# Sharing the last loads, adds and stores of a routed feed-forward kernel among SyncE, ScalarE, GpSimd and VectorE

## The chip, the cores and the metric

The kernel runs on one core of a Trainium2 chip. The metric is the device time of one execution in microseconds (us); lower is better.

## The reference

The program is one transformer layer on `x` of 4 sequences x 256 tokens x 128 features in float32:

```python
x = x + xattn(layernorm(x), ctx, ctx)        # 16 heads of 8, alibi bias, softmax
h = layernorm(x)
probs = softmax(h @ gate_w + gate_b)         # 8 experts
top_w, top_idx = top_k(probs, 2); top_w /= sum(top_w)
out_e = (silu(h @ w1[e]) * (h @ w3[e])) @ w2[e]
x = x + sum over the 2 chosen e of top_w * out_e
```

What matters here is the last line: each of the 1024 tokens has two chosen experts, so the output is its residual plus two weighted results.

## The kernel before

The attention runs sequence by sequence. While it runs, each token is routed, and its normalised row (with weight, target row and token number) is written by GpSimd's indirect stores into a DRAM table `slots`, sorted by expert. The feed-forward part then works through 23 tiles of 128 slots (SLOT_TILES). For a tile t, SyncE loads the rows `xs` and the expert's up weights, TensorE transposes (line 684), multiplies by w1 and w3 (line 694) and by w2 (line 727), ScalarE takes the silu (line 899), VectorE multiplies (line 1424) and weighs the result into `y[:, t]` (`result`, line 1430). For the first 21 tiles (STORED) GpSimd sends y by an indirect store to the DRAM buffer `results`, two rows for each token next to each other (line 1054, semaphore y_out). The last 2 tiles (DIRECT) do not go through DRAM: VectorE compares token numbers (`match`, line 1437) and TensorE adds those tiles onto the residual in two PSUM banks, `sums_ps` (`add_results`, line 713, semaphore sums_done); it is done at 190.3 us.

The tail is where the change lies. `results` is loaded back in four pieces of 256 tokens: 256 KB each, 2 KB for each partition. SyncE waits until all 21 indirect stores have landed (line 429) and issues the four loads into `y_all` (line 431, semaphores y_in[0] to y_in[3]). VectorE, for each piece in turn, adds the two results of a token (line 1471, called the first add or sum; both inputs in SBUF, through `link`, which waits for it), then adds the bank of `sums_ps` (line 1475, the own add; one input in PSUM) into `y_sum`, and raises y_summed. SyncE waits for y_summed and stores the piece, 128 KB, to `out` (line 434), then waits for all four stores (line 435). Each engine works through its own instructions in the order written; the wait of one holds all that stand behind it on that engine. `y_sum` is a part of the SBUF tensor `tokens`, and is named so in the profile.

ScalarE issues one DMA at the start (line 784) and none later; its last work is the silu of tile 22. GpSimd's last work is the indirect store of tile 20. SyncE's and ScalarE's DMAs go through two different queues (q1 and q10 in the profile).

Of the kernel before, what the change touches and what calls it, by code (L numbers as in the profile page):

```python
# [35 lines left out]
P = 128  # L36
BATCH, SEQ, D = 4, 256, 128
HEADS, HEAD_DIM = 16, 8
EXPERTS, FFN, TOP_K = 8, 512, 2
EPS = 1e-5  # L40

TILES = BATCH * SEQ // P
TPB = SEQ // P
# [11 lines left out]
TOKENS = BATCH * SEQ  # L55
# [12 lines left out]
STORED = SLOT_TILES - DIRECT  # L68
UP_BUFFERS = 6
UP_ROWS = D * 2 * FFN // SEQ  # L70
ROUNDS = tuple((TPB * b, TPB * (b + 1)) for b in range(BATCH))
NEVER = 3e38
def constants():

# [39 lines left out]
def build(nc, x, ctx_in, gate_w, gate_b, w2, up_w, consts, route, every_token, out, slots, results):  # L114
    F32, F32R, BF16 = mybir.dt.float32, mybir.dt.float32r, mybir.dt.bfloat16
    I32 = mybir.dt.int32
    ALU, ACT, AX = mybir.AluOpType, mybir.ActivationFunctionType, mybir.AxisListType
    ds = bass.ds

    with ExitStack() as stack:  # L120
# [3 lines left out]
        def sem(name):  # L124
            return stack.enter_context(nc.semaphore(name))
# [59 lines left out]
        limits = sb("limits", [P, 3])  # L185
        place = sb("place", [P, len(ROUNDS), TPB + 1, EXPERTS])
        own_place = sb("own_place", [P, TILES, EXPERTS])
# [23 lines left out]
        y_all = sb("y_all", [P, TILES, TOP_K, D])  # L211
        y_sum = x_norm
# [25 lines left out]
        def round_logits(r):  # L238

            lo, hi = ROUNDS[r]  # L240
            bank = banks[:, 1] if r == BATCH - 2 else misc
            return bank[:, SEQ:SEQ + (hi - lo) * EXPERTS].rearrange("p (t e) -> p t e", e=EXPERTS)

        def round_ranks(r):

            lo, hi = ROUNDS[r]
            bank = banks[:, 0] if r == BATCH - 2 else misc
# [30 lines left out]
        y_out = sem("y_out")  # L278
        tokens_in = sem("tokens_in")
        results_zeroed = sem("results_zeroed")  # L280
        y_in = [sem(f"y_in{i}") for i in range(TILES // TPB)]
        out_sem = sem("out_sem")
# [47 lines left out]
        down_done = sem("down_done")  # L330
        y_done = sem("y_done")
        y_summed = sem("y_summed")
        hits_ready = sem("hits_ready")
        sums_done = sem("sums_done")

        def after(n):

# [7 lines left out]
        @block.sync  # L345
        def _(sp):
            tiled = lambda a: a.rearrange("(n p) d -> p n d", p=P)
            sp.dma_start(x_in[:, 0:TPB], tiled(x)[:, 0:TPB]).then_inc(first_in, 16)
            sp.dma_start(k_in[:], tiled(ctx_in)[:, 0:TPB]).then_inc(k_loaded, 16)
            sp.dma_start(x_in[:, TPB:], tiled(x)[:, TPB:]).then_inc(rest_in, 16)  # L350
            sp.dma_start(gate_sb[:], gate_w).then_inc(gate_in, 16)
            sp.dma_start(bias_sb[:], gate_b.partition_broadcast(P)).then_inc(gate_in, 16)

            def load_keys(b):
                sp.wait_ge(k_nat_ready, b)
                sp.wait_ge(v_ready, b)
                sp.dma_start(k_in[:], tiled(ctx_in)[:, ds(TPB * b, TPB)]).then_inc(k_loaded, 16)

            sp.dma_start(rc[:], route).then_inc(route_in, 16)

            def fill_pads(experts):

                for e in experts:
                    sp.dma_start(slots[e * TOKENS:(e + 1) * TOKENS, :]
                                 .rearrange("(n p) c -> p n c", p=P),
                                 pads[:, e:e + 1].broadcast_to([P, TOKENS // SLOTS, ROW]))\
                        .then_inc(pads_in, 16)

            def copy_x(b):

                sp.wait_ge(x_norm_ready, b + 1)
                ts = slice(TPB * b, TPB * (b + 1))
                sp.dma_start(xm[:, ts, 1, 0:D], xm[:, ts, 0, 0:D]).then_inc(x_copied[b], 16)

            load_keys(1)
            load_keys(2)
            sp.wait_ge(pads_ready, 1)
            fill_pads(range(EXPERTS))
            sp.dma_start(slots[EXPERTS * TOKENS:, :].rearrange("(n p) c -> p n c", p=P),
                         pads[:, EXPERTS:]).then_inc(pads_in, 16)  # L380
            load_keys(3)
            copy_x(0)
            for e in range(EXPERTS):
                sp.dma_start(w_down[:, e * FFN:(e + 1) * FFN].rearrange("p (j d) -> p j d", d=D),
                             w2.rearrange("(n p) d -> p n d", p=P)[:, e * FT:(e + 1) * FT])\
                    .then_inc(w_in, 16)
            sp.dma_start(token_no[:], every_token.partition_broadcast(P)).then_inc(tokens_in, 16)
            sp.dma_start(results[0:TOP_K * TOKENS, :].rearrange("(p r) d -> p r d", p=P),
                         zeros[:, 0:D].unsqueeze(1).broadcast_to([P, TOP_K * TOKENS // P, D]))\
                .then_inc(results_zeroed, 16)  # L390

            copy_x(1)
            copy_x(2)

            def load_slots(tiles):

                for t in tiles:
                    first = sp.value_load(tile_row[0:1, t:t + 1], min_val=0,
                                          max_val=SLOT_ROWS - SLOTS)
                    sp.dma_start(xs[:, t, :], slots[ds(first, SLOTS), :]).then_inc(xs_in[t], 16)  # L400

            def load_up(t):

                if t >= UP_BUFFERS:
                    sp.wait_ge(up_done, t - UP_BUFFERS + 1)
                first = sp.value_load(tile_weights[0:1, t:t + 1], min_val=0,
                                      max_val=(EXPERTS - 1) * UP_ROWS)
                sp.dma_start(w_up[t % UP_BUFFERS][:], up_w[ds(first, UP_ROWS), :]
                             .rearrange("(p a) c -> p (a c)", p=P))\
                    .then_inc(up_in[t % UP_BUFFERS], 16)  # L410

            sp.wait_ge(rows_ready, 1)
            load_up(0)
            sp.wait_ge(slots_out[0], 16 * TOP_K * SEEN // P)
            load_slots([0])
            load_up(1)
            load_slots(range(1, EARLY))
            for t in range(2, EARLY):
                load_up(t)
            sp.wait_ge(rows_ready, 2)  # L420
            sp.wait_ge(slots_out[1], 16 * TOP_K * SEQ // P)
            for t in range(EARLY, SLOT_TILES):
                load_slots([t])
                load_up(t)


            parts = results[0:TOP_K * TOKENS, :].rearrange("(p t k) d -> p t k d", p=P, k=TOP_K)
            pieces = [slice(i * TPB, (i + 1) * TPB) for i in range(TILES // TPB)]
            sp.wait_ge(y_out, 16 * STORED)
            for i, ts in enumerate(pieces):  # L430
                sp.dma_start(y_all[:, ts], parts[:, ts]).then_inc(y_in[i], 16)
            for i, ts in enumerate(pieces):
                sp.wait_ge(y_summed, i + 1)
                sp.dma_start(tiled(out)[:, ts], y_sum[:, ts]).then_inc(out_sem, 16)
            sp.wait_ge(out_sem, 16 * len(pieces))


# [1 line left out]
        def _(pe):  # L439
# [96 lines left out]
            def turn_x(r, bank):  # L536

                lo, hi = ROUNDS[r]
                for t in range(lo, hi):
# [4 lines left out]
            def gate(r):  # L544

                lo, hi = ROUNDS[r]
                for t in range(lo, hi):
# [5 lines left out]
            def rank(r):  # L553

                lo, hi = ROUNDS[r]
                ranks = round_ranks(r)
# [223 lines left out]
        def _(act):  # L780
# [142 lines left out]
            for t in range(EARLY, SLOT_TILES):  # L923
                silu_gate(t)
                if t + 1 < SLOT_TILES:
                    keep_slots(t + 1)


        @block.gpsimd
        def _(pool):  # L930
# [121 lines left out]
            for t in range(STORED):  # L1052
                pool.wait_ge(y_done, t + 1)
                nc.gpsimd.indirect_dma_start(  # L1054
                    out=results, out_offset=bass.IndirectOffsetOnAxis(
                        xs[:, t, TARGET_COL:TARGET_COL + 1].bitcast(I32), 0),
                    in_=y[:, t, :], in_offset=None).then_inc(y_out, 16)


        @block.vector  # L1060
        def _(dve):
# [5 lines left out]
            def link(ins):  # L1067

                steps[0] += 1
                ins.then_inc(dve_chain, 1)  # L1070
                dve.wait_ge(dve_chain, steps[0])
# [23 lines left out]
            nc.vector.memset(nothing[:], 0.0)  # L1095
            nc.vector.memset(limits[:, 0:1], -NEVER / 2)
            nc.vector.memset(limits[:, 1:2], 1.0)
# [143 lines left out]
            def choose(r):  # L1241
# [4 lines left out]
                for t in range(lo, hi):  # L1246
# [5 lines left out]
                    .then_inc(logits_shifted, 1)  # L1252
                link(nc.vector.memset(top[:, ts, TOP_K:], NEVER))
                for t in range(lo, hi):
# [212 lines left out]

            for i in range(TILES // TPB):
                ts = slice(i * TPB, (i + 1) * TPB)
                dve.wait_ge(y_in[i], 16)  # L1470
                link(nc.vector.tensor_tensor(y_sum[:, ts], y_all[:, ts, 0], y_all[:, ts, 1],
                                             ALU.add))
                dve.wait_ge(sums_done, i // 2 + 1)
                own = sums_ps[i // 2].rearrange("p (t d) -> p t d", d=D)
                nc.vector.tensor_tensor(y_sum[:, ts], own[:, i % 2 * TPB:(i % 2 + 1) * TPB],
                                        y_sum[:, ts], ALU.add)\
                    .then_inc(y_summed, 1)
# [28 lines left out]
```

## Time and profile before

| | |
|---|---|
| median of 3 runs | 196.92 us (195.86 to 198.69) |
| profiled execution, its own time | 196.57 us |
| span of its trace | 194.8 us |
| mean granted TensorE clock | 0.977 of full |
| last indirect store landed | 185.36 us |
| last add of VectorE ended | 192.51 us |

Times inside the trace count from the span's start. PE is TensorE's matmul, PEld its weight load, DVE VectorE, ACT ScalarE, POOL GpSimd, SP SyncE; SPq, ACTq and POOLq are their queues of instructions that issue DMAs. A busy time is that of an engine's instructions, without waits. A DMA's time to landing counts from the start of its issue to its semaphore.

### The profile page before, as it was taken

How to read it: one execution, taken by the hardware profiler on the slowest of the kernel's cores; microseconds unless marked ns; L12 is line 12 of the kernel's file. 1: busy time of each engine (PE TensorE's matmuls, PEld its weight loads, DVE VectorE, ACT ScalarE, POOL GpSimd, SP SyncE). 2: the span in 40 equal slices, each digit the busy share in tenths (PEclk: the TensorE clock that was granted, in tenths of full speed). 3: DMA queues.
4: the chain of work that ended last, by engine and by line, in shares of the span. 5: the costliest groups of instructions: out<-in, count | busy, mean ns of one | idle time of the engine just before them, and what ended most of it. 6: DMA issues, size and time to landing. Idle time of an engine off the chain costs nothing.

```text
span 194.8 us, 4807 instructions
## 1 busy us (share of the span) xinstructions
PE 177.7 (91%) x1673; PEld 161.1 (83%) x1673; DVE 107.8 (55%) x382; ACT 70.2 (36%) x127; POOL 59.7 (31%) x85
## 2 busy tenths in 40 slices
PE   7798999998999979999999399899999999999980
PEld 7675988887898858988789288796899999999980
DVE  3888655566577864777567484331333343335534
ACT  2452545356334643345530253131233323322300
POOL 1455001054100675003715425133033323332400
PEclk9999999999999999999999859999999999999997
DMA  5211000599999998000100556899898768810064
GB/s 192 79 30 28 4 0 0 154 169 203 197 186 158 282 284 252 2 3 0 57 30 28 135 152 171 269 277 282 285 286 247 243 227 251 240 62 27 30 198 125
DMA packets 28695, 28.47 MB, mean 146 GB/s; under 512 B 2224, under 2 KB 24368, under 8 KB 28672
## 3 DMA queue, kind: packets, MB, share of 16 engines
q1 hardware_dynamic: 27344, 25.26, 51.6%
q0 software_dynamic: 1184, 2.45, 3.6%
q10 hardware_dynamic: 144, 0.46, 0.6%
q8 instruction: 14, 0.23, 0.5%
q14 instruction: 9, 0.07, 0.1%
HBM read 18.98 MB, written 8.78 MB: 143 GB/s over the span
## 4 chain that ended last, share of the span: by engine, by line
PE 64%; DVE 14%; DMA 9%; issue 5%; SPq 3%; POOL 3%; POOLq 0%; DVEq 0%
PE banks L694 18%; PE banks L727 9%; PE banks L521 6%; PE banks L455 6%; PE banks L525 5%; PE banks L523 5%; PE banks L481 5%; PE banks L448 3%; DVE neg_max L1146 3%; DMA y_all<-results 2%; DMA w_up<-in_up 2%; DMA slots<-xm,place_i 2%; PE banks L532 2%; POOL slots L998 2%; DVE bn L1080 1%
## 5 line engine op out<-in xcount | busy, mean ns | idle before, releaser
L694 PE MATMUL banks<-xst,w_up 128*128 128x128 f32 x368 | 46.2, 280 | 2.7 <-DMA w_up<-in_up 1.0
L694 PEld LDWEIGHTS banks<-xst,w_up 128*128 128x128 f32 x368 | 43.9, 196 | 3.8 <-issue 2.6
L807 ACT ACTIVATE probs<-banks 128x768 f32<-128x768 f32 x32 | 25.7, 811 | 27.5 <-PE banks L488 27.4
L1424 DVE TENSOR_TENSOR hid<-silu,banks 128x512 f32<-128x512 f32 x23 | 15.8, 688 | 33.5 <-PE banks L694 33.5
L1054 POOL DMA_INDIRECT results<-y,xs x21 | 20.7, 985 | 43.0 <-DVE y L1430 43.0
L899 ACT ACTIVATE silu<-banks 128x512 f32<-128x512 f32 x23 | 13.7, 597 | 36.0 <-PE banks L694 36.0
L521 PE MATMUL banks<-v_nat,probs 128*128 128x128 f32 x128 | 26.3, 287 | 0.0
L1144 DVE TENSOR_REDUCE neg_max<-banks 128x2 f32<-128x256 f32 x32 | 13.5, 423 | 21.8 <-PE banks L473 21.7
L727 PE MATMUL banks<-w_down,hid 128*128 x184 | 24.4, 276 | 0.7 <-DVE y L1430 0.7
L525 PE MATMUL banks<-v_nat,probs 128*128 128x128 f32 x128 | 24.8, 275 | 0.0
L523 PE MATMUL banks<-v_nat,probs 128*128 128x128 f32 x128 | 24.7, 275 | 0.0
L727 PEld LDWEIGHTS banks<-w_down,hid 128*128 128x128 f32 x184 | 22.4, 192 | 1.4 <-issue 1.4
L1146 DVE TENSOR_REDUCE neg_max<-banks 128x2 f32<-128x512 f32 x32 | 21.8, 680 | 0.0
L998 POOL DMA_INDIRECT slots<-xm,place_i x16 | 15.9, 992 | 16.8 <-issue 10.8
L455 PE MATMUL banks<-cb 128*128 128x256 bf16 x128 | 20.1, 273 | 0.7 <-ACT qk_t L797 0.3
L521 PEld LDWEIGHTS banks<-v_nat,probs 128*128 128x128 f32 x128 | 19.3, 191 | 1.2
L525 PEld LDWEIGHTS banks<-v_nat,probs 128*128 128x128 f32 x128 | 19.4, 192 | 0.0
L523 PEld LDWEIGHTS banks<-v_nat,probs 128*128 128x128 f32 x128 | 19.4, 192 | 0.0
L1014 POOL TENSOR_TENSOR pool_attn<-o_nat,r_den 128x128 f32<-128x128 f32 x6 | 2.4, 408 | 52.4 <-DVE r_den L1174 52.4
L575 PE MATMUL banks<-zeros 128*128 128x128 bf16 x162 | 13.5, 254 | 1.1 <-POOL zeros L984 1.1
L455 PEld LDWEIGHTS banks<-cb 128*128 128x128 bf16 x128 | 11.9, 99 | 2.6 <-issue 0.6
L797 ACT ACTIVATE qk_t<-banks 128x512 fp32r<-128x512 f32 x16 | 9.3, 596 | 12.4 <-PE banks L448 12.4
(137 smaller groups left out, 243.1 us busy)
## 6 DMA issues: line engine op xcount, KB each, us to landing
w_up<-in_up SPq DMA_DIRECT2D x23, 512.0 KB, 4.6
slots<-pads SPq DMA_DIRECT2D x8, 524.0 KB, 11.5
w_down<-in_L_ffn_w SPq DMA_DIRECT2D x8, 256.0 KB, 5.3
xs<-slots SPq DMA_DIRECT2D x23, 65.5 KB, 3.6
results<-zeros SPq DMA_DIRECT2D x1, 1024.0 KB, 8.7
y_all<-results SPq DMA_DIRECT2D x4, 256.0 KB, 4.1
k_in<-in_ctx SPq DMA_DIRECT2D x4, 128.0 KB, 3.1
token_no<-in_every_token SPq DMA_DIRECT2D x1, 512.0 KB, 6.1
```

The lines of the kernel that those rows point to most:

```text
L455: nc.tensor.matmul(diagonal(banks_[:, j]), cb[:, 0, :], mask.unsqueeze(1).broadcast_to([P, 2, P]), start=True, stop=False, skip_group_chec ...
L521: nc.tensor.matmul(out_h[:, 0], p[:, 0:P], own[:, 0], start=True, stop=True, skip_group_check=True)
L523: nc.tensor.matmul(out_h[:, 1], p[:, P:SEQ], own[:, 0], start=True, stop=False, skip_group_check=True)
L525: last = nc.tensor.matmul(out_h[:, 1], p[:, SEQ:SCORE_COLS], own[:, 1], start=False, stop=True, skip_group_check=True)
L694: last = nc.tensor.matmul(ps[:, j * P:(j + 1) * P], w_up[t % UP_BUFFERS][:, m * FFN + j * P:m * FFN + (j + 1) * P], xst[t % 2][:], start=T ...
L727: last = nc.tensor.matmul(y_ps, hid[t % 2][:, j * P:(j + 1) * P], w_down[:, ds(own + j * D, D)], start=j == 0, stop=j == FT - 1, skip_grou ...
L807: nc.scalar.activation(probs[g % 2][half][:], s2[half][:, :, 0:SCORE_COLS], ACT.Exp)\
L899: nc.scalar.activation(silu[t % 2][:], g_ps[t % 2], ACT.Silu).then_inc(silu_done, 1)
L998: nc.gpsimd.indirect_dma_start(out=slots, out_offset=bass.IndirectOffsetOnAxis(place_i[:, t, k:k + 1], 0), in_=xm[:, t, k, :], in_offset=N ...
L1054: nc.gpsimd.indirect_dma_start(out=results, out_offset=bass.IndirectOffsetOnAxis(xs[:, t, TARGET_COL:TARGET_COL + 1].bitcast(I32), 0), in_ ...
L1146: return nc.vector.tensor_reduce(neg_max[:, 1, hs], s1[:, :, P:P + SEQ], AX.X, ALU.max, negate=True).then_inc(max_done[half], 1)
L1424: nc.vector.tensor_tensor(hid[t % 2][:], silu[t % 2][:], u_ps[t % 2], ALU.mult)\
```

## The change

SyncE keeps the loads and stores of pieces 0 and 2. ScalarE, behind its last silu, waits for the indirect stores as SyncE does and issues the loads of pieces 1 and 3, then their stores once they are summed, and waits for all stores too. The first add of pieces 1 and 3 is made by GpSimd (semaphore pair_summed), that of 0 and 2 by VectorE as before; the own add of all four stays with VectorE, in the order 0, 1, 2, 3.

```diff
--- before.py
+++ after.py
@@ -69,6 +69,7 @@
 UP_BUFFERS = 6
 UP_ROWS = D * 2 * FFN // SEQ
 ROUNDS = tuple((TPB * b, TPB * (b + 1)) for b in range(BATCH))
+SP_PIECES, ACT_PIECES = (0, 2), (1, 3)
 NEVER = 3e38
 def constants():
 
@@ -330,8 +331,13 @@
         down_done = sem("down_done")
         y_done = sem("y_done")
         y_summed = sem("y_summed")
+        pair_summed = sem("pair_summed")
         hits_ready = sem("hits_ready")
         sums_done = sem("sums_done")
+
+        parts = results[0:TOP_K * TOKENS, :].rearrange("(p t k) d -> p t k d", p=P, k=TOP_K)
+        pieces = [slice(i * TPB, (i + 1) * TPB) for i in range(TILES // TPB)]
+        tiled_out = out.rearrange("(n p) d -> p n d", p=P)
 
         def after(n):
 
@@ -424,14 +430,12 @@
                 load_up(t)
 
 
-            parts = results[0:TOP_K * TOKENS, :].rearrange("(p t k) d -> p t k d", p=P, k=TOP_K)
-            pieces = [slice(i * TPB, (i + 1) * TPB) for i in range(TILES // TPB)]
             sp.wait_ge(y_out, 16 * STORED)
-            for i, ts in enumerate(pieces):
-                sp.dma_start(y_all[:, ts], parts[:, ts]).then_inc(y_in[i], 16)
-            for i, ts in enumerate(pieces):
+            for i in SP_PIECES:
+                sp.dma_start(y_all[:, pieces[i]], parts[:, pieces[i]]).then_inc(y_in[i], 16)
+            for i in SP_PIECES:
                 sp.wait_ge(y_summed, i + 1)
-                sp.dma_start(tiled(out)[:, ts], y_sum[:, ts]).then_inc(out_sem, 16)
+                sp.dma_start(tiled_out[:, pieces[i]], y_sum[:, pieces[i]]).then_inc(out_sem, 16)
             sp.wait_ge(out_sem, 16 * len(pieces))
 
 
@@ -925,6 +929,14 @@
                 if t + 1 < SLOT_TILES:
                     keep_slots(t + 1)
 
+            act.wait_ge(y_out, 16 * STORED)
+            for i in ACT_PIECES:
+                act.dma_start(y_all[:, pieces[i]], parts[:, pieces[i]]).then_inc(y_in[i], 16)
+            for i in ACT_PIECES:
+                act.wait_ge(y_summed, i + 1)
+                act.dma_start(tiled_out[:, pieces[i]], y_sum[:, pieces[i]]).then_inc(out_sem, 16)
+            act.wait_ge(out_sem, 16 * len(pieces))
+
 
         @block.gpsimd
         def _(pool):
@@ -1055,6 +1067,11 @@
                     out=results, out_offset=bass.IndirectOffsetOnAxis(
                         xs[:, t, TARGET_COL:TARGET_COL + 1].bitcast(I32), 0),
                     in_=y[:, t, :], in_offset=None).then_inc(y_out, 16)
+
+            for i in ACT_PIECES:
+                pool.wait_ge(y_in[i], 16)
+                nc.gpsimd.tensor_tensor(y_sum[:, pieces[i]], y_all[:, pieces[i], 0],
+                                        y_all[:, pieces[i], 1], ALU.add).then_inc(pair_summed, 1)
 
 
         @block.vector
@@ -1467,9 +1484,12 @@
 
             for i in range(TILES // TPB):
                 ts = slice(i * TPB, (i + 1) * TPB)
-                dve.wait_ge(y_in[i], 16)
-                link(nc.vector.tensor_tensor(y_sum[:, ts], y_all[:, ts, 0], y_all[:, ts, 1],
-                                             ALU.add))
+                if i in ACT_PIECES:
+                    dve.wait_ge(pair_summed, i // 2 + 1)
+                else:
+                    dve.wait_ge(y_in[i], 16)
+                    link(nc.vector.tensor_tensor(y_sum[:, ts], y_all[:, ts, 0], y_all[:, ts, 1],
+                                                 ALU.add))
                 dve.wait_ge(sums_done, i // 2 + 1)
                 own = sums_ps[i // 2].rearrange("p (t d) -> p t d", d=D)
                 nc.vector.tensor_tensor(y_sum[:, ts], own[:, i % 2 * TPB:(i % 2 + 1) * TPB],
```

## Rows read from the trace of the kernel before

**Rows 1.** The page: busy time (share of the span) xinstructions; the chain by engine.
```profile
PE 177.7 (91%) x1673; PEld 161.1 (83%) x1673; DVE 107.8 (55%) x382; ACT 70.2 (36%) x127; POOL 59.7 (31%) x85
...
PE 64%; DVE 14%; DMA 9%; issue 5%; SPq 3%; POOL 3%; POOLq 0%; DVEq 0%
```

**Rows 2.** Chain of waits in order of time: start us, us, what.
```profile
182.82 2.54 DMA results<-y,xs
...
185.38 0.34 SPq L431
...
185.75 0.43 SPq L431
...
186.23 4.59 DMA y_all<-results
...
192.09 0.42 DVE tokens L1475
```

**Rows 3.** The four loads, DMA issues (KB, us to landing); timeline of the fourth.
```profile
y_all<-results SPq DMA_DIRECT2D x1, 256.0 KB, 3.3
...
y_all<-results SPq DMA_DIRECT2D x1, 256.0 KB, 3.6
...
y_all<-results SPq DMA_DIRECT2D x1, 256.0 KB, 4.6
...
186.70 0.43 SPq L431 DMA_DIRECT2D y_all<-results  x1
y_all<-results SPq DMA_DIRECT2D x1, 256.0 KB, 4.8
```

**Rows 4.** Windows: stretch, us, busy time of each engine, PEclk, DMA share, GB/s.
```profile
186.20:188.00 1.80, 1.80 (x18) 1.80 (x17) 0.35 (x1) 0.00 (x0) 0.00 (x0) 1.00 0.78 213
188.00:190.00 2.00, 2.00 (x20) 2.00 (x19) 1.24 (x4) 0.00 (x0) 0.00 (x0) 1.00 0.88 300
190.00:190.50 0.50, 0.29 (x3) 0.10 (x1) 0.37 (x1) 0.00 (x0) 0.00 (x0) 1.00 0.21 78
...
189.00:189.50 0.50, 0.50 (x7) 0.50 (x6) 0.47 (x3) 0.00 (x0) 0.00 (x0) 1.00 1.00 340
```

**Rows 5.** Timeline of VectorE from 191.3 us: start us, us.
```profile
191.30 0.42 DVE L1475 TENSOR_TENSOR tokens<-banks,tokens 128x256 f32<-128x256 f32 x1
191.65 0.41 DVE L1471 TENSOR_TENSOR tokens<-y_all 128x256 f32<-128x256 f32 x1
```

**Rows 6.** Timeline, DMA issues and waits of SyncE's queue: the stores.
```profile
192.55 0.37 SPq L434 DMA_DIRECT2D out<-tokens  x1
...
out<-tokens SPq DMA_DIRECT2D x1, 128.0 KB, 1.8
...
SPq L434 <- DVE tokens L1475: 4.2, 4, 2.5
```

**Rows 7.** Timeline of ScalarE: its one DMA issue, and its last work.
```profile
0.93 0.38 ACTq L784 DMA_DIRECT2D cf<-in_consts  x1
...
183.09 0.60 ACT L899 ACTIVATE silu<-banks 128x512 f32<-128x512 f32 x1 [1.51 <-PE banks L694]
```

**Rows 8.** GpSimd: adds of line 946 (ns min/median/max); one behind an indirect store.
```profile
L946 POOL TENSOR_TENSOR tokens<-k_in,tokens x4: 723/743/835, 6.0 to 67.2; 128x256 fp32r<-128x256 f32 x4
...
107.81 0.96 POOL L998 DMA_INDIRECT slots<-xm,place_i  x1 [0.30 <-issue]
108.80 0.73 POOL L975 TENSOR_TENSOR rstd<-veps,power 128x2 f32<-128x2 f32 x1
```

**Rows 9.** Timeline of two places where adds of VectorE meet adds of GpSimd.
```profile
66.35 0.73 POOL L954 TENSOR_TENSOR tokens<-k_in,zeros 128x256 fp32r<-128x256 f32 x1
...
66.46 0.65 DVE L1158 TENSOR_TENSOR max_nat<-neg_max,max_nat 128x8 fp32r<-128x8 f32 x1
...
43.96 0.87 POOL L967 TENSOR_TENSOR v_nat<-k_in,zeros 128x128 f32<-128x128 f32 x2
...
44.43 0.68 DVE L1135 TENSOR_TENSOR tokens<-tokens 128x256 fp32r<-128x256 f32 x1
```

## The prediction

> **What bounds the kernel now.** I read the page first. TensorE is busy for nine tenths of the span, and the chain that ended last is TensorE for 64% of it [rows 1]. None of that is touched: the change lies wholly behind the last indirect store of results. So the next view is that chain in order of time, from 182.82 us on [rows 2]; the reader is to see five steps. The last indirect store lands at 185.36. SyncE issues the loads of y_all. The third load, issued at 186.23, lands 4.59 us later, at 190.82. Then VectorE works to 192.51, with two adds for the third piece and two for the fourth. After that come the fourth store and the end. From 185.38 to the span's end at 194.8 there are 9.4 us, and only they can change: 4.8% of the span.
>
> Next I asked for each load by itself: issued at 185.38, 185.75, 186.23 and 186.70 [rows 2, 3], landing after 3.3, 3.6, 4.6 and 4.8 us, so at 188.7, 189.35, 190.83 and 191.5. Is it the issuing, at 0.34 to 0.43 us each, or the moving of data that sets these? The windows say the data [rows 4]. From 186.2 on the 16 DMA engines are busy for 78% (213 GB/s), 88% (300 GB/s) and 21% (78 GB/s) of three stretches. 213 x 1.8 + 300 x 2.0 + 78 x 0.5 = 1.02 MB, all but 0.03 MB of the four pieces of 262 kB, so nothing to speak of moved before 186.2. All has been moved by about 190.1, and the last landing follows 1.4 us later. All four loads were issued by 187.13, when less than a quarter had moved (0.93 us x 213 GB/s = 0.20 MB). The queue was never short of work.
>
> VectorE's adds of 0.42 us stand in the timeline [rows 5]: the next piece's first add starts 0.35 us after an own add (191.30 to 191.65), the own add 0.44 us after the first add (191.65 to 192.09 [rows 2]), so 0.03 us after that one's end. The fourth piece, landed at 191.5, waits for VectorE only until 191.65. The last store is issued at 192.55 and lands after 1.8 us, at 194.35 [rows 6].
>
> **The change part by part.**
> 1. Two of the four load issues go from SyncE to ScalarE. It removes 0.43 us of issue in front of piece 2 (counting from 0) and two issues in front of piece 3. ScalarE's last work ends at 183.69 [rows 7], so nothing is queued behind its new wait for y_out, and its one present issue cost 0.38 us [rows 7], like SyncE's. Pieces 0 and 1 are now issued together at 185.38, pieces 2 and 3 at about 185.8. As the data is the limit, this buys nothing at the end. What it changes is the order: two queues are served side by side, so I expect 0 and 1 to land nearly together near 189.3 and 2 and 3 nearly together. Bounds for the latter: 190.7, if the 340 GB/s that the best half microsecond reached [rows 4] held throughout (1.05 MB in 3.1 us from 186.2, plus 1.4 us), and 192.0 (the third rival). I take 191.4, nearest to today's 191.5.
>
> The Trainium skill speaks against a gain here too ("DMA: Bandwidth & Descriptors", section "Issuing engines are not separate DMA queues"): transfers from several engines run on the same 16 DMA engines and interleave, so only issue time is saved. By that rule the last landing stays at 191.5; had the saved issue counted in full, it would be 0.9 us earlier. The windows above agree with the rule.
>
> 2. Two first adds go from VectorE (0.42 us each) to GpSimd. GpSimd's 128x256 adds of two SBUF tensors take 0.72 to 0.84 us, mostly 0.73 [rows 8]. Its last indirect store has landed by 185.36 [rows 2], so it is free. Going from an indirect store, ended at 108.77, to an add costs it 0.03 us [rows 8]. VectorE is given back 0.44 us for piece 3, but must await 0.73 us plus a handover, for which I take the 0.03 us between VectorE's linked adds.
>
> 3. The two adds at once. Where GpSimd adds from SBUF, VectorE's adds with both inputs in SBUF are stretched [rows 9]: a 128x8 add took 0.65 us, longer than the 128x256 adds of the tail, and ended at 67.11, 0.03 us after GpSimd's add; a 128x256 add took 0.68 us, where those of the tail took 0.42, and ended at 45.11, 0.28 us after GpSimd's second add of that row. So VectorE's sum of piece 2, met by GpSimd's of piece 3, costs between 0.42 us and 0.73 + 0.28 = 1.01 us. In the other order GpSimd's add costs between 0.73 us and 0.42 + 0.73 = 1.15 us. The add of own results has one input in PSUM and I count it unhindered at 0.42 us.
>
> The Trainium skill has this as a lock ("SBUF — State Buffer", "Who interferes with whom"): a VectorE instruction with two SBUF inputs and a GpSimd one that reads SBUF exclude each other for a whole instruction. By that rule one of the two orders below must hold, never the free overlap; the stretched rows agree.
>
> The sum, from both pieces landed at 191.4. GpSimd first: its add 191.42 to 192.15, VectorE's sum until 192.43, own add of piece 2 from 192.46, that of piece 3 from 0.35 us later, 192.81 to 193.23. VectorE first: sum until 191.84, own add until 192.29, GpSimd's add until 192.15 (not held) or 192.57 (held), so the last own add runs from 192.3 or 192.6 and ends at 192.7 to 193.05. I take 193.0, between the ends of 192.7 and 193.2 and nearer to a held add, as both of the rows show one held, against 192.51: +0.5 us.
>
> 4. Two of the stores go to ScalarE. The last store had no issue before it that mattered (SyncE waited for VectorE each time, 4.2 us over four [rows 6]), so nothing is gained: 0. Stores 2 and 3 are now 0.4 instead of 0.8 us apart, and 131 kB takes about 0.5 us of the engines at 280 GB/s, a rate between those of the two long windows; between 0 and +0.3 us, I take 0, since the store ahead has a start of nearly its own length. The final wait is in two queues instead of one, side by side: 0. The first half (pieces 0 and 1) may finish some tenths later; its stores have 2 us of cover, until the last is issued.
>
> Profiled execution: 196.57 + 0.5 = 197.1 us. The median of the three runs shown is 0.35 us above it, so **197.4 us** against 196.92. A measurement of this kernel can tell about 2%, 3.9 us, from no change; this is within it.
>
> **The rivals.**
> - Order kept: the two queues are served so that landings stay as they are. Then VectorE does piece 2 until 191.72, GpSimd adds piece 3 from 191.52 to 192.25, and the last own add, from 192.28, ends at 192.7: +0.2, 197.1 us. For it: rate-bound data. Against: there are now two queues, both with work.
> - Faster landing: with two queues the engines lose less. They were at 78 and 88%, not full, until 190.0, and had half a microsecond at 340 GB/s [rows 4]. Last landing 190.7, tail of 1.3 to 1.83 us behind it: 192.0 to 192.5, so 0 to -0.5 us, about 196.6 us at the median. Against: a share of 88% leaves only a tenth to win, and most of the loss stands ahead of 188.0 (22% of 1.8 us against 12% of 2.0 us).
> - Slower by the stores: today every store sits behind all loads in one queue. Afterwards store 0, issued near 190, can share the DMA engines with the load of piece 3, in the other queue. Place: y_in[3]. Price: 131 kB at 280 GB/s, 0.5 us, so 192.0 for the landing; with the slower order of adds (1.83 us) 193.8, +1.3, and +0.3 for the two last stores side by side: 198.5 us. It decides once store 0 is issued before the last load's data is through (190.1 now).
> - GpSimd or ScalarE pays several microseconds before its first new instruction. The 0.03 us at 108.77 and the idle time of both engines ahead of the tail speak against it. It is the only thing that could pass 2%.
>
> **How the numbers follow.** Forecast 0.50, order kept 0.20, faster landing 0.15, stores in the way 0.12, beyond 2% slower 0.02, beyond 2% faster 0.01 (that would need 3.9 of 9.4 us, of which 3.9 us is data and 3 us two landings). The mechanisms span 196.5 to 198.5 us; the three runs before scattered by -1.1 and +1.8 us around their median, more than all of this. The range is 196.0 to 198.9 us. Faster by over 2%: 0.01, within 2%: 0.97, slower by over 2%: 0.02.
>
> **What would show it.** In the changed profile: ScalarE's first load issue within 0.1 us of SyncE's; piece 1 landing before 189.8 and close to piece 0; pieces 2 and 3 within 0.4 us of each other, after 191.0; two GpSimd adds of 0.73 us or more; VectorE's sum of piece 2 longer than 0.6 us, or GpSimd's second add longer than 0.9 us; the last own add ending between 192.6 and 193.3 if the loads start at 185.38. It is wrong if piece 3 lands before 190.9, if VectorE's and GpSimd's adds overlap with neither stretched, or if TensorE's part before 185 us moves by more than 0.5 us.

## The result, and the profile after

The kernel with the change takes 197.24 us (median of 20 runs, 196.28 to 199.01) against 196.20 us (20 runs, 195.21 to 198.88) for the kernel before. The ratio is 1.0057, with an interval of 1.0034 to 1.0079: 0.7 to 1.5 us slower, within the 2% but clear of noise. The profiled execution took 197.13 us, against 196.57 before, and its span is 195.3 us against 194.8. TensorE's work and its clock (0.98) are as they were; the last indirect store lands at 185.44, 0.08 us later.

The page's chain now ends in another way. The page, then the chain of waits of the changed kernel in order of time (start us, us, what); both answer to [rows 1, 2]:

```profile
PE 178.2 (91%) x1673; PEld 161.5 (83%) x1673; DVE 107.4 (55%) x380; ACT 70.1 (36%) x127; POOL 60.8 (31%) x87
```

```profile
182.93 2.51 DMA results<-y,xs
185.44 0.02 issue
185.46 4.36 DMA y_all<-results
189.82 0.07 issue
189.89 0.72 POOL tokens L1073
190.61 0.55 issue
191.16 0.83 POOLq L121
191.99 0.02 issue
192.02 0.42 DVE tokens L1495
```

A piece of POOLq at L121 stands between GpSimd's first add and VectorE's last one. L121 is no instruction of the kernel: it is its line `with ExitStack() as stack:` (L120 before the change), at whose end the block of the engines' programs ends. The chain is to be mistrusted in this place, where GpSimd's second add belongs (191.20 to 191.98, below). But it is the hint of an instruction that nobody wrote out: GpSimd's drain at the end of the block.

The loads, one DMA issue at a time (KB, us to landing); they answer to [rows 3]:

```profile
y_all<-results SPq DMA_DIRECT2D x1, 256.0 KB, 4.1
...
y_all<-results ACTq DMA_DIRECT2D x1, 256.0 KB, 4.4
...
y_all<-results SPq DMA_DIRECT2D x1, 256.0 KB, 5.0
...
y_all<-results ACTq DMA_DIRECT2D x1, 256.0 KB, 5.3
```

Issued at 185.46 (two), 185.84 and 185.87, they land at 189.6, 189.8, 190.8 and 191.1. Both queues are served at once: piece 0 comes 0.9 us later than before, piece 3 0.4 us earlier. The windows of the changed kernel (stretch, us, busy time by engine, PEclk, DMA share, GB/s) against [rows 4]:

```profile
186.20:188.00 1.80, 1.80 (x19) 1.80 (x18) 0.35 (x1) 0.00 (x0) 0.00 (x0) 1.00 0.83 150
188.00:190.00 2.00, 2.00 (x20) 2.00 (x19) 0.41 (x1) 0.00 (x0) 0.11 (x1) 1.00 0.96 356
190.00:190.50 0.50, 0.39 (x4) 0.20 (x2) 0.44 (x2) 0.00 (x0) 0.50 (x1) 1.00 0.31 115
```

The rate is lower first (150 instead of 213 GB/s) and higher then (356 instead of 300), and the data is again through soon after 190.

The adds, in the timeline of all engines (start us, us, idle before and its releaser), against [rows 5]:

```profile
190.65 0.42 DVE L1495 TENSOR_TENSOR tokens<-banks,tokens 128x256 f32<-128x256 f32 x1 [0.17 <-POOL tokens L1073]
190.99 0.42 DVE L1491 TENSOR_TENSOR tokens<-y_all 128x256 f32<-128x256 f32 x1
...
191.20 0.78 POOL L1073 TENSOR_TENSOR tokens<-y_all 128x256 f32<-128x256 f32 x1 [0.59 <-DMA y_all<-results]
191.44 0.43 DVE L1495 TENSOR_TENSOR tokens<-banks,tokens 128x256 f32<-128x256 f32 x1
192.02 0.42 DVE L1495 TENSOR_TENSOR tokens<-banks,tokens 128x256 f32<-128x256 f32 x1 [0.15 <-POOL tokens L1073]
```

The last own add ends at 192.44, 0.07 us *earlier* than before. The last store, issued at 192.47 with 1.9 us to landing, has landed by 194.35, as before ([rows 6]). Up to there the change has cost nothing in this trace, yet the span ends 0.5 us later. What lies between is in the instructions of the program's end. First SyncE's waits in the changed kernel (us in total, times, longest), then the end's instructions in it and in the kernel before (ns min/median/max, first and last start in us):

```profile
SPq L121 <- DMA out<-tokens: 2.1, 1, 2.1
SPq L121 <- PEq L121: 0.8, 1, 0.8
```

```profile
L121 POOLq EVENT_SEMAPHORE  x2: 17/17/17, 195.1 to 195.2; - x2
...
L121 POOLq DRAIN  x1: 3932/3932/3932, 191.2 to 191.2; - x1
...
L121 ACTq DRAIN  x1: 8/8/8, 194.5 to 194.5; - x1
L121 SPq DRAIN  x1: 12/12/12, 194.5 to 194.5; - x1
```

```profile
L120 POOLq EVENT_SEMAPHORE  x2: 17/17/17, 194.6 to 194.7; - x2
L120 POOLq DRAIN  x1: 4547/4547/4547, 182.6 to 182.6; - x1
...
L120 SPq DRAIN  x1: 13/13/13, 194.5 to 194.5; - x1
```

At the end of the block each engine drains, and all meet. Before, GpSimd's drain ended at 187.14 (182.59 + 4.55), 3.10 us after its last indirect store's instruction (182.82 + 1.22), and SyncE's at 194.56 was the last. Now GpSimd's ends at 195.10 (191.16 + 3.93), 3.11 us after its last add (191.98), and SyncE and ScalarE, done at 194.53, wait for it. The view of waits puts SyncE's last 0.8 us down to PEq, but that engine's drain had ended by 190.4 (it started at 188.2 and took 2.20 us). The step behind the last drain is GpSimd's: in all eleven traces of this study its first EVENT_SEMAPHORE starts 0.02 to 0.05 us after the last of the drains, whoever's that is, and those of the other engines follow 0.1 us later.

### The profile page after: what moved, and what is told of

The parts are those of the page before. It is cut to its first block, busy times and chain, and to the rows that moved or that the text cites. A ratio compares the mean times of both kernels' runs of the same rounds, so it can differ in the third digit from the quotient of the medians.

```text
span 195.3 us, 4808 instructions
## 1 busy us (share of the span) xinstructions
PE 178.2 (91%) x1673; PEld 161.5 (83%) x1673; DVE 107.4 (55%) x380; ACT 70.1 (36%) x127; POOL 60.8 (31%) x87
## 4 chain that ended last, share of the span: by engine, by line
PE 69%; DVE 11%; DMA 7%; issue 5%; SPq 3%; POOL 2%; POOLq 0%; ACT 0%; DVEq 0%
PE banks L698 19%; PE banks L731 9%; PE banks L525 6%; PE banks L459 6%; PE banks L527 5%; PE banks L529 5%; PE banks L485 5%; PE banks L452 4%; DVE neg_max L1163 4%; PE banks L579 3%; DMA w_up<-in_up 2%; DMA y_all<-results 2%; PE banks L536 2%; DVE neg_max L1161 2%; DMA slots<-xm,place_i 2%
## 5 line engine op out<-in xcount | busy, mean ns | idle before, releaser
L698 PE MATMUL banks<-xst,w_up 128*128 128x128 f32 x368 | 47.0, 283 | 2.3 <-ACT xst L910 0.9
L698 PEld LDWEIGHTS banks<-xst,w_up 128*128 128x128 f32 x368 | 44.5, 198 | 3.6 <-issue 2.8
```

Source lines behind the costliest of these rows:

```text
L698: last = nc.tensor.matmul(ps[:, j * P:(j + 1) * P], w_up[t % UP_BUFFERS][:, m * FFN + j * P:m * FFN + (j + 1) * P], xst[t % 2][:], start=T ...
```

## The experiments

The theory from here on: **GpSimd's drain** takes some 3.1 us behind its last instruction, whatever that was, and the program ends 0.2 us behind the last drain. Rivals: ScalarE's added final wait lengthens the end; the two queues cost or gain. Traces differ in where the tail begins (the loads are issued between 185.4 and 187.0 in the traces of this study, though nothing ahead of them was changed), so the table counts from the first load's issue in each trace, in us.

| kernel | last landing of y_all | last own add ended | GpSimd's last instruction ended | its drain ended | SyncE's drain ended | span ended |
|---|---|---|---|---|---|---|
| before | 6.11 | 7.14 | -1.33 | 1.76 | 9.19 | 9.40 |
| e5_pool_middle | 5.73 | 6.78 | 5.08 | 8.17 | 8.83 | 9.04 |
| e4_pool_last | 5.39 | 6.57 | 6.73 | 9.83 | 8.61 | 10.06 |
| e4b_pool_last | 5.67 | 6.95 | 7.12 | 10.21 | 9.00 | 10.45 |
| e2_queue_back | 5.23 | 6.54 | 6.08 | 9.20 | 8.60 | 9.43 |
| the change | 5.67 | 6.98 | 6.53 | 9.64 | 9.08 | 9.87 |
| e7_change_again | 5.79 | 7.10 | 6.64 | 9.76 | 9.19 | 9.99 |
| e6_no_act_wait | 5.75 | 7.06 | 6.60 | 9.71 | 9.14 | 9.94 |
| e1_adds_back | 5.88 | 7.60 | -1.32 | 1.77 | 9.67 | 9.88 |
| e3_pool_piece1 | 5.73 | 7.26 | 5.22 | 8.33 | 9.33 | 9.54 |
| e8_other_pairs | 5.68 | 7.23 | 6.16 | 9.28 | 9.43 | 9.64 |

**e4_pool_last, e4b_pool_last and e5_pool_middle: the drain alone.** To the kernel before, one memset on GpSimd that nothing needs:

```diff
                     in_=y[:, t, :], in_offset=None).then_inc(y_out, 16)
+            pool.wait_ge(y_summed, 4)
+            nc.gpsimd.memset(power[:], -0.5)
```

> The kernel before, with one 128x8 memset on GpSimd that waits for the last own add; nothing needs it. Theory of the drain: it runs near 192.6, its drain ends 3.1 us later near 195.75, the span near 195.95, so +1.1 to +1.3 us, though every load, add and store stays as it was. Rival (GpSimd's drain was long only because of its indirect stores or its 0.8 us adds): no change of time.

> e4_pool_last once more, since its ratio (1.0113, +2.2 us) is more than the 1.2 us that its trace shows behind the last own add. If the profiled end is typical, the ratio is near 1.006; if runs without the profiler have a longer drain, it is again near 1.011.

e5 is the same with `pool.wait_ge(y_summed, 2)`:

> The kernel before with the same memset on GpSimd as in e4_pool_last, but waiting for the own add of piece 1 instead of that of piece 3. Theory of the drain: it runs near 190.5, its drain ends near 193.7, before SyncE's at 194.5, so no change of time (within 0.2 us). Rival (any GpSimd work in the tail costs, by waking the engine or by its wait on VectorE's semaphore): +1 us or more, as in e4_pool_last.

GpSimd in e4b's timeline, the drain from the instructions of its end, and SyncE's waits:

```profile
193.98 0.11 POOL L1060 MEMSET power<- 128x8 f32 x1 [8.34 <-DVE tokens L1478]
```

```profile
L120 POOLq DRAIN  x1: 3218/3218/3218, 194.0 to 194.0; - x1
L120 SPq DRAIN  x1: 13/13/13, 196.0 to 196.0; - x1
```

```profile
SPq L120 <- PEq L120: 1.4, 1, 1.4
```

A memset of 0.11 us puts the end of the drain 3.1 us behind itself, so neither the indirect stores nor adds of 0.7 us are needed for it. SyncE, done at 195.96, then stands for 1.4 us (the row of PEq above) until GpSimd's drain has ended at 197.18. In both traces the drain ends 1.2 us after SyncE's (9.83 against 8.61, 10.21 against 9.00). The ratios were 1.0113 (1.0080 to 1.0146) and 1.0081 (1.0054 to 1.0107). e5, whose memset runs 1.7 to 2.0 us earlier and whose drain is covered, measured 0.9998 (0.9974 to 1.0022): nothing. That the cost is the drain's and has a threshold is shown by this pair. Its size is less settled: the ratios give 1.6 to 2.9 us and 1.1 to 2.1 us, their middles more than the traces' 1.2 us. The traced execution of e4b, 199.21 us, is among its slowest, 2.6 us above the traced one of the kernel before; its drain is no longer than the others (3.09 us), but its first load is issued 1.6 us later, where nothing was changed. So scatter ahead of the tail can make an excess of this size. Whether it does so in the executions without a trace, or whether their drain is longer, stays open.

**e6_no_act_wait: is it ScalarE's wait?**

```diff
-            act.wait_ge(out_sem, 16 * len(pieces))
```

> The change without ScalarE's final wait for the stores; SyncE still waits for all of them. Theory of the drain: nothing changes, the end stays 3.3 us after GpSimd's last add, +0.5 to +1.1 us on the kernel before. Rival (the second waiting engine lengthens the end): 0.5 us faster than the change.

1.0044 (1.0021 to 1.0068), and the span ended at 9.94, between the two traces of the change. Without its wait ScalarE's drain ends at 7.67 behind the first issue, GpSimd's still at 9.71: the wait costs nothing that these runs show.

**e7_change_again: the change a second time.**

> The change itself beside these runs, for a second trace of its tail. Theory of the drain: the drain again ends 3.1 us after GpSimd's last add and after SyncE's; the ratio is near 1.0057, the landings of the four loads within 0.5 us of those of the first trace. Rival (the first trace was an odd one): SyncE's or VectorE's drain ends last.

1.0064 (1.0034 to 1.0094), every entry of the table within 0.12 us of the first trace.

**e1_adds_back: two queues, all adds on VectorE.**

```diff
-            for i in ACT_PIECES:
-                pool.wait_ge(y_in[i], 16)
-                nc.gpsimd.tensor_tensor(...).then_inc(pair_summed, 1)
...
-                if i in ACT_PIECES:
-                    dve.wait_ge(pair_summed, i // 2 + 1)
-                else:
-                    dve.wait_ge(y_in[i], 16)
-                    link(nc.vector.tensor_tensor(...))
+                dve.wait_ge(y_in[i], 16)
+                link(nc.vector.tensor_tensor(...))
```

> The change with the adds of all pieces on VectorE again, loads and stores still in two queues. Theory (the end is set by GpSimd's drain, which ended 3.1 us after GpSimd's last add, 0.58 us after SyncE's): GpSimd's drain again ends near 187.1, the span ends 0.45 us after the last landing. But with pieces 0 and 1 landing at 189.6 and 189.9, VectorE's eight adds in a row end near 192.9, so the last landing is near 194.75 and the span 195.2: +0.3 to +0.5 us on the kernel before. Rival (the added wait and drain of ScalarE lengthen the end): the gap between last landing and span's end stays at 0.98 us, so the span is 195.7, +0.9 us. Rival (two queues cost nothing or gain): last add before 192.5 and no change of time.

1.0044 (1.0006 to 1.0083). The gap from SyncE's drain to the end is 0.21 us, as before: the drain is off the path. But now VectorE is the bound. Its timeline, first and last add (start us, us):

```profile
190.22 0.43 DVE L1484 TENSOR_TENSOR tokens<-y_all 128x256 f32<-128x256 f32 x1 [2.60 <-DMA y_all<-results]
...
193.05 0.42 DVE L1488 TENSOR_TENSOR tokens<-banks,tokens 128x256 f32<-128x256 f32 x1
```

With piece 0 landing 4.3 us after its issue, eight adds stand in one row of 3.26 us without a gap, where with one queue the first four ran while pieces 2 and 3 were still on their way. So the two queues alone cost as well: the last own add ends at 7.60, in a single trace, against 6.57 to 7.14 in the four single-queue traces with the same adds (before, e4, e4b, e5).

**e2_queue_back: one queue, GpSimd's adds kept.**

```diff
-            for i in SP_PIECES:
+            for i in range(4):
                 sp.dma_start(y_all...)
-            for i in SP_PIECES:
+            for i in range(4):
                 sp.wait_ge(y_summed, i + 1)
...
-            act.wait_ge(y_out, 16 * STORED)
-            ...
-            act.wait_ge(out_sem, 16 * len(pieces))
```

> The change with loads and stores all in SyncE's queue again; GpSimd still adds pieces 1 and 3. Theory of the drain: piece 3 lands near 191.5, GpSimd's add ends near 192.3, its drain near 195.4, the span near 195.6: +0.7 to +0.9 us on the kernel before, with SyncE's last store landed at 194.5. Rival (ScalarE's wait lengthens the end): gap back to 0.40 us, span 194.9, +0.1 us.

The drain ended 0.60 us after SyncE's (9.20 against 8.60), with ScalarE idle: the gap is GpSimd's. The end was 9.43, since this trace's loads were the fastest of all (5.23). The ratio, 1.0018 (0.9978 to 1.0057), does not tell it from the kernel before nor from the change; the +0.7 to +0.9 us expected lies inside it.

**e3_pool_piece1: only piece 1 on GpSimd.**

```diff
-            for i in ACT_PIECES:
+            for i in (1,):
                 pool.wait_ge(y_in[i], 16)
...
-                if i in ACT_PIECES:
+                if i == 1:
```

> The change with only piece 1 added by GpSimd. Theory of the drain: GpSimd's last add ends near 190.6, its drain near 193.7, before the last landing, so the end is 0.40 to 0.45 us after the landing. VectorE's last add ends near 192.65, landing near 194.55, span 195.0: +0.1 to +0.3 us on the kernel before, 0.3 to 0.6 us faster than the whole change. Rival (ScalarE's wait): gap 0.98 us, span 195.5, no faster than the whole change.

The drain ended 1.0 us before SyncE's, and the ratio is 1.0001 (0.9969 to 1.0032), with a span that ended at 9.54, 0.3 to 0.45 us before those of the change. GpSimd's help costs nothing that can be told (0.3% either way) where it ends early enough; it brings nothing over the kernel before.

**e8_other_pairs: who starts first.** GpSimd adds pieces 0 and 2, VectorE pieces 1 and 3, each ahead of both own adds of its half:

```diff
-            for i in ACT_PIECES:
+            for i in SP_PIECES:
                 pool.wait_ge(y_in[i], 16)
...
+            for half in range(2):
+                dve.wait_ge(y_in[2 * half + 1], 16)
+                link(nc.vector.tensor_tensor(...))
+                dve.wait_ge(pair_summed, half + 1)
+                ... own adds of pieces 2 * half and 2 * half + 1
```

> The change with the pairs exchanged: GpSimd makes the first add of pieces 0 and 2, VectorE that of 1 and 3 ahead of both own adds. GpSimd's add of piece 0 then starts 0.2 to 0.3 us before VectorE's of piece 1. Theory that the two adds exclude each other: VectorE's first add of piece 1 takes 0.65 to 0.75 us instead of 0.42, ending 0.28 us after GpSimd's; and if pieces 2 and 3 land 0.3 us apart again, the same happens there. Rival (they run freely side by side, as in the change's trace, where GpSimd started 0.2 us after VectorE and took 0.78 instead of 0.72 us): VectorE's take 0.42 us. Theory of the drain: GpSimd's last add ends near 6.15 us after the first load's issue, its drain near 9.25, SyncE's near 9.3 to 9.4, so the span ends near 9.6 to 9.7 us behind the first load's issue, against 9.87 to 9.99 with the change; +0.3 to +0.8 us on the kernel before.

VectorE's first adds and GpSimd's, from the timelines of the two engines (start us, us):

```profile
190.00 0.80 DVE L1488 TENSOR_TENSOR tokens<-y_all 128x256 f32<-128x256 f32 x1 [2.65 <-DMA y_all<-results]
...
191.50 0.54 DVE L1488 TENSOR_TENSOR tokens<-y_all 128x256 f32<-128x256 f32 x1
```

```profile
189.79 0.72 POOL L1073 TENSOR_TENSOR tokens<-y_all 128x256 f32<-128x256 f32 x1 [5.51 <-DMA y_all<-results]
191.04 0.73 POOL L1073 TENSOR_TENSOR tokens<-y_all 128x256 f32<-128x256 f32 x1 [0.52 <-DMA y_all<-results]
```

GpSimd's adds end at 190.51 and 191.77, VectorE's at 190.80 and 192.04: 0.29 and 0.27 us behind, the 0.28 us of [rows 9]. VectorE, starting second, is held; GpSimd loses nothing. In the change it was the other way round, VectorE at 190.99 and GpSimd at 191.20, and that order cost GpSimd 0.06 us (0.78 or 0.79 instead of 0.72 us in the change, e7, e6 and e2). The Trainium skill has this as a lock held by whoever starts first ("SBUF — State Buffer", "Who interferes with whom"); the traces agree for VectorE as the second. GpSimd as the second took only 0.06 us more, though VectorE's add had 0.21 us left to run; why so little, no run here shows. The ratio was 1.0039 (1.0012 to 1.0066), and the span ended at 9.64, as expected, with GpSimd's drain (9.28) just covered by SyncE's (9.43). So here, as in e1, the kernel is slower than before with the drain off the path: the drain is not the only way in which this division of the work can cost. But e3, whose drain is covered too, came out at 1.0001, and its interval overlaps both, so what the rest is stays open.

## Why the prediction was right or wrong

The time was right: 197.4 forecast, 197.24 measured, "within 2%" and on the slower side; +0.5 us forecast for the profiled execution, +0.56 found. Both matches are in part luck. The 197.4 stood on a median of 196.92 from three runs, while twenty gave 196.20: against those the change costs 1.0 us by the medians (0.7 to 1.5 us by the ratio), not 0.5. And the reason given for the +0.5 was not the one that the trace shows.

- *Step 1, the landings.* That the data and not the issues set the last landing held, and so did the pairwise order. The pieces of a pair are 0.3 us apart, not together, and the first pair came later than the 189.3 that I took (189.6 and 189.8), the second earlier than the 191.4 (190.8 and 191.1). Over all traces the last landing is 5.2 to 6.1 us after the first issue with one queue (five traces, mean 5.6) and 5.7 to 5.9 with two (six traces, mean 5.8): no gain, perhaps 0.1 us of loss. The trace of before on which I worked was at the slow end, 6.11, which the prediction could not know. The rival of order kept is out, that of faster landing too: 356 GB/s came, but behind 150 GB/s. The delay of piece 0, which I passed over as having cover, takes away VectorE's head start; e1's one trace shows it costing some 0.5 to 1.0 us where VectorE makes all adds.
- *Step 2, GpSimd's adds.* 0.72 and 0.78 us, free from 184.1 on and without a delay before the first one: right.
- *Step 3, the two adds at once.* I priced a held add and took 193.0 for the last own add; it ended at 192.44. The mechanism is real (e8) but its condition, both pieces landing together so that GpSimd starts first or at once, did not hold: piece 3 came 0.3 us later and VectorE's add was ahead. The signs that I had named for it failed: the sum of piece 2 took 0.42 us, not over 0.6, and GpSimd's second add 0.78, not over 0.9. This is the term that was mis-sized: +0.5 priced, -0.07 found.
- *Step 4, the stores and the end.* Stores in two queues: 1.9 instead of 1.8 us to landing, nothing. ScalarE's wait: nothing (e6). But the sum ended with the last store's landing and took what lies behind it as fixed. The step that failed is the word "free" for GpSimd: it had an end of its own to make, 3.1 us of drain, covered by 7.4 us before (187.14 against 194.56) and uncovered by 0.57 us now. The kernel before's list of instructions at the program's end shows it, and I did not read it.
- *The rivals.* The fourth one, several microseconds paid by GpSimd, was right about the amount and wrong about the place: behind its last instruction, not ahead of its first. Since 2.5 us of it were hidden, it did not pass 2%. Slower by the stores: store 0 was issued at 190.50, with the data through, so its condition did not arise.

The span behind the first load's issue is 9.87 to 9.99 us in the two traces of the change and in e6's, and 9.40 and 9.04 in those of before and e5: 0.7 us on average, at the lower end of the measured 0.7 to 1.5 us. Single traces scatter by 0.4 us here, so I do not divide it further than this: 0.57 us of uncovered drain, and little from landings and adds. SyncE's drain ended at 9.08 to 9.19 in these three traces and at 8.61 to 9.19 (mean 8.9) in the four with the loads and adds of before: 0.2 us later, less than the scatter. What makes up the rest to the middle of the measured range, 1.1 us, no trace shows. Undoing either half gave 1.0018 and 1.0044, whose intervals overlap the change's; e3, which keeps the queues and covers the drain, came back to 1.000, and its interval (up to 1.0032) ends just below that of the change (from 1.0034), but not clear of those two. No version tried beats the kernel before.

## What to carry to other kernels

Before work is moved to an idle engine near the end of a program, look at how that engine ends: here GpSimd needs its last instruction to be over 3.1 us before the others are done, and any later one, however small, sets the end. Splitting loads that are bound by data over two queues made the first piece late here and the last one no earlier, which hurts where the consumer works piece by piece. A term of a sum that ends in "the last store has landed" needs the rows behind it too.

## What the runs showed of the hardware

- GpSimd's drain at the program's end ended 3.09 to 3.11 us after its last instruction in all eleven traces, whether that was an indirect store (before, e1), an add of 0.72 to 0.79 us or a memset of 0.1 us. VectorE's ended 0.05 us after its last add in all eleven, and SyncE's took 0.01 us.
- Two queues with work share the DMA engines from the start: the first piece took 4.1 to 4.3 us to land instead of 3.0 to 3.7.
- VectorE's add with two SBUF inputs, started 0.2 to 0.5 us after GpSimd's, ended 0.27 to 0.29 us after it; GpSimd's, started 0.2 us after VectorE's, took 0.78 or 0.79 instead of 0.72 us (the change, e2, e6, e7).
